# Layer-1 attention of a two-layer transformer block: the products with V of a pair of heads as one run, the auxiliary jobs in the other steps

## Chip, cores and metric

The kernel runs on one core of one Trainium2 chip. The metric is device time in microseconds (us), the median of several executions. Engines: PE is TensorE's matrix multiply, PEld its weight load, DVE is VectorE, ACT ScalarE, POOL GpSimd, SP SyncE, which here only issues DMAs.

## What is computed

The reference is a sequence of two pre-norm layers on x of shape (8, 512, 128): latent attention and a capacity-limited mixture of experts (layer 0), then attention and a top-2 mixture of experts (layer 1). The change touches the attention of layer 1 alone:

```
x = x + L0_attention(layernorm(x));  x = x + L0_moe(layernorm(x))
r = layernorm(x)                                   # layer 1, per batch of 512 tokens
cp = leaky_relu(r @ Wc.T + bc)                     # 128 columns q, 128 k, 1024 v
q, k: 16 heads of 8 columns;  v: 16 heads of 64 columns
attn = softmax(q @ k.T / sqrt(8))                  # not causal, 512 x 512 for each head
proj = leaky_relu(concat_heads(attn @ v) @ Wo.T + bo)
x = x + r + proj
x = x + L1_moe(layernorm(x))
```

## The kernel before, in words

`attention1` handles the 8 batches in a software pipeline written out by hand. One `time` is one batch of scores. It has 8 pairs of heads `p` (`PAIRS`), and each pair has 4 steps `v` (`TT`, one for each tile of 128 keys). A step is called (p, v) below. Every engine goes through the same nested loops over `time`, `p` and `v` in its own order, and the engines meet only through semaphores. Times -2 and -1 are a prologue, time 8 is the tail.

In a step PE does, in this order:
- `scores(s, v)`, line 1138: two bf16 products (both heads of the pair, 64 rows each) into `S`, which has one buffer. Each half waits until ACT has taken the exponential of the half before it.
- `maxima(m, pair, v)`, line 1149: two bf16 products for a later pair into `WORK` (two buffers), from which DVE's `reduce` (line 932) takes the row maxima.
- an auxiliary job, if the table `AUX` has one at (p, v). Its entries are (p, v, name, offset of the batch). All jobs write to the one PSUM tile `AX1`, and a job waits until the job before it has been evacuated (`aux_free`).
- `values(n)`, line 1163: for the key tile two steps back, V times the exponentials of both heads, in float32, 64 columns of the array each, into `O` (one buffer for each pair, over its four key tiles).

The jobs and who evacuates them: `XT` (transpose of the normalised x; DVE, line 971), `Q` and `K` (ACT line 1069, then DVE line 954), `VA0..3` and `VB0..3` (a token tile of the first or second half of the V columns; DVE adds the bias, line 942, and a step later does the leaky step `leaky_values` within SBUF, line 949), `MT0..3` (transposes of the split maxima; ACT, line 1060; SP then stores them as rows of `q_stack`), `SUM0..3` (sums of exponentials over the keys; DVE, line 977), `PJA` and `PJB` (output projection in two halves; chunks 0, 1 and 4, 5 are multiplied ahead of the job by `project`, chunks 2, 3 and 6, 7 in the job; PJB adds PJA's result by a product with the identity, line 1174; ACT lines 1075 and 1078, DVE line 980), and `PTR` (transpose back; DVE line 985 adds it to x, after which `statistics` prepares the last layer norm).

ACT's order in a step: at v = 2 first `keep` (line 1050, copies `O` of the pair before to `ctxT`; it waits for all four key tiles), then `exponent(s, v)` (line 1041, one activation for each head), then an evacuation, then the layer norm of a later batch at one pair. The exponentials go to a ring `PT` of 6 steps. DVE's order: `reduce`, the leaky step owed from the step before, `reciprocals` at v = 1 (it waits for a DMA), the evacuation. POOL adds pairs of key tiles of exponentials for `SUM` (`add_keys`, line 876, twice a pair), multiplies `ctxT` by the reciprocals (`normalise`, line 884), and splits maxima (lines 862 to 868). SP's queue is written out in a fixed order of restacking, storing sums, storing rows of maxima, folding sums and spreading reciprocals.

The few lines that set the order of the job on `AX1` and of the leaky step:

```
                    k = aux_turn[(name, b)]
                    ...
                    if k >= 1:
                        pe.wait_ge(aux_free, k)
```

Of the kernel before, what the change touches and what calls it, by code (L numbers as in the profile page):

```python
# [14 lines left out]
B = 8  # L15
TT = T // P
NT = B * TT
HEADS = 16
PAIRS = HEADS // 2
# [56 lines left out]
def attention0(nc, ctx, X, MV, RSTD, C, w, scratch, x_in):  # L76
# [17 lines left out]
    def sem(name):  # L94
        return ctx.enter_context(nc.semaphore(L + name))

    AUX = [(0, 1, "MT1", 0), (0, 2, "XT", 2), (1, 1, "CK", 2), (1, 2, "OT3", -1), (2, 0, "Q", 2), (2, 1, "MT2", 0),
           (2, 2, "CTX", -1), (3, 1, "K", 2), (3, 2, "OT0", 0), (4, 0, "OUT", -1), (4, 1, "MT3", 0), (4, 2, "V", 2),
# [3 lines left out]
    def aux_at(time, p, v):  # L102
        return [(n, time + off) for (pp, vv, n, off) in AUX if (pp, vv) == (p, v) and 0 <= time + off < B]

# [497 lines left out]
def attention1(nc, ctx, X, MV, RSTD, C, w, scratch, ffn_out):  # L602
# [6 lines left out]
    SLOTS = B * PAIRS  # L609
    GROUPS = SLOTS // 2  # L610
    RING = 6

    buffers = ExitStack()

    def sb(name, shape, dt=F32):
        return buffers.enter_context(nc.sbuf_tensor(L + name, shape, dt))
# [4 lines left out]
    def sem(name):  # L621
        return ctx.enter_context(nc.semaphore(L + name))

    AUX = [(0, 2, "SUM3", -1), (0, 3, "VB0", 0), (1, 0, "MT1", 0), (1, 1, "VB1", 0), (1, 3, "VB2", 0),
# [3 lines left out]
    TIMES = range(-2, B + 1)  # L628

    def aux_at(time, p, v):  # L630
        return [(n, time + off) for (pp, vv, n, off) in AUX if (pp, vv) == (p, v) and 0 <= time + off < B]

# [9 lines left out]
    def step_before(time, p, v):  # L642
        n = TT * (PAIRS * time + p) + v - 1
        return n // (TT * PAIRS), n // TT % PAIRS, n % TT
# [5 lines left out]
    def max_pair(time, p):  # L650
        return slot_at(time, p + 4) if p < 4 else slot_at(time + 1, p - 4)

    def group_after(s, slots):
        g = (s - slots) // 2
        return g if (s - slots) % 2 == 0 and 0 <= g < GROUPS else None

    with buffers:
        XN = sb("xn", [P, TT, D])
        XT = sb("xT", [P, 2, T])
# [8 lines left out]
        MT = sb("max_rows", [2 * PARTS, 2, 2, T], BF16)  # L668
        PT = sb("probs", [P, RING, 2, T])
        PS = sb("prob_sums", [P, 3, 2, 2, T])  # L670
# [67 lines left out]
        with nc.Block(no_gpsimd_drain=True) as block:  # L738
# [107 lines left out]
            def _(pool):  # L846
# [23 lines left out]
                def add_keys(s, c):  # L870
                    n = TT * s + 2 * c
                    if c == 0 and s >= 3:
                        g = (s - 3) // 2
                        pool.wait_ge(aux_full, aux_turn[(f"SUM{g % 4}", g // 4)] + 1)
                    pool.wait_ge(exp_done, 2 * (n + 2))
                    pool.tensor_tensor(PS[:, s % 3, c], PT[:, n % RING], PT[:, n % RING + 1], ALU.add)\  # L876
                        .then_inc(ps_done, 1)
# [28 lines left out]
            def _(dve):  # L906
                steps = [0]

                def combine(b):
                    xs = X[:, b * TT:(b + 1) * TT, :]  # L910
                    dve.wait_ge(ffn_in[b], 16)
                    dve.tensor_tensor(xs, xs, FF[:, b], ALU.add).then_inc(added, 1)
                    dve.wait_ge(added, b + 1)
                    norm.statistics(dve, X, b)
# [88 lines left out]
                for time in TIMES:  # L1003
                    for p in range(PAIRS):
                        s = PAIRS * time + p
                        if (time, p) == (-2, 7):
                            combine(1)
                            norm_coefficients(1)
                            for b in range(2, 5):
                                combine(b)  # L1010
                        if (time, p) == (-1, 1):
                            for b in range(5, B):
                                combine(b)
                        if (time, p) == (-1, 4):
                            norm_coefficients(2)
                        for v in range(TT):
                            pair = max_pair(time, p)
                            if pair is not None:
                                reduce(m, pair, v)
                                m += 1  # L1020
                            for name, b in aux_at(*step_before(time, p, v)):
                                if name[0] == "V":
                                    leaky_values(name, b)
                            if v == 1 and group_after(s, 3) is not None:
                                reciprocals(group_after(s, 3))
                            if (p, v) == (4, 3) and 0 <= time - 1 < B:
                                statistics(time - 1)
                            for name, b in aux_at(time, p, v):
                                evacuate(name, b)

            @block.scalar
            def _(act):
                def exponent(s, v):
                    n = TT * s + v
                    if n >= RING:
                        old = n - RING
                        act.wait_ge(pv_done, old + 1)
                        act.wait_ge(ps_done, old // 2 + 1)
                    for half in range(2):
                        act.wait_ge(s_full, 2 * n + half + 1)  # L1040
                        act.activation(PT[:, n % RING, half, :], S[:, half, :], ACT.Exp,  # L1041
                                       scale=scale).then_inc(exp_done, 1)
# [63 lines left out]
                for time in TIMES:  # L1106
                    for p in range(PAIRS):
                        for v in range(TT):
                            s, before = slot_at(time, p), slot_at(time, p - 1)
                            if v == 2 and before is not None:  # L1110
                                keep(before)
                            if s is not None:
                                exponent(s, v)
                            for name, b in aux_at(time, p, v):
                                evacuate(name, b)
                            if time == -2 and (p, v) == (7, 1):
                                norm.roots(act, 1)
                            if time == -1 and (p, v) == (2, 0):
                                norm.roots(act, 2)
                            if p == 3 and 0 <= time + 2 < B:  # L1120
                                layernorm(time + 2, v)
                            if (p, v) == (6, 1) and 0 <= time + 2 < B:
                                high_parts(time + 2)
                            if (p, v) == (7, 0) and 0 <= time + 2 < B:
                                middle_parts(time + 2)

            @block.tensor
            def _(pe):
# [24 lines left out]
                def values(n):  # L1153
                    s, kt = divmod(n, TT)
                    b, p = divmod(s, PAIRS)
                    if kt == 0 and s >= 1:
                        pe.wait_ge(ou_done, s)
                    if p % 4 == 0:
                        pe.wait_ge(leaky, leaky_turn[(f"V{'AB'[p // 4]}{kt}", b)] + 1)
                    pe.wait_ge(exp_done, 2 * n + 2)  # L1160
                    for half in range(2):
                        at = DV * (2 * p + half)
                        i = pe.matmul(O[DV * half:DV * half + DV, :], V[:, kt, at:at + DV], PT[:, n % RING, half, :],  # L1163
                                      start=(kt == 0), stop=(kt == TT - 1))
                    i.then_inc(pv_done, 1)
# [58 lines left out]
                for time in TIMES:  # L1224
                    for p in range(PAIRS):
                        for v in range(TT):
                            s, pair = slot_at(time, p), max_pair(time, p)
                            if s is not None:
                                scores(s, v)
                            if pair is not None:  # L1230
                                maxima(m, pair, v)
                                m += 1
                            if (p, v) == (3, 1) and 0 <= time - 1 < B:
                                pe.wait_ge(aux_free, aux_turn[("PJB", time - 1)])
                                project(time - 1, (4, 5), "PJB")
                            if (p, v) == (7, 2) and 0 <= time < B:
                                pe.wait_ge(aux_free, aux_turn[("PJA", time)])
                                project(time, (0, 1), "PJA")
                            for name, b in aux_at(time, p, v):
                                aux(name, b)  # L1240
                            n = TT * (PAIRS * time + p) + v - 2
                            if 0 <= n < TT * SLOTS:
                                values(n)


E = 8
# [655 lines left out]
```

## Time and profile before

| | us |
|---|---|
| median of 3 runs | 1689.0 (1688.07 to 1689.01) |
| the profiled execution, time | 1688.16 |
| the profiled execution, span | 1686.4 |
| PE busy over the span | 1298.9 |
| DVE, POOL, ACT busy over the span | 903.5, 807.1, 774.7 |
| scores of layer-1 attention, first start | 695.2 |
| values of layer-1 attention, last start | 1330.5 |

The rows below say, for each instruction or merged group of them: start in us from the beginning of the span, length, engine, line of the kernel, operation, output and inputs, count, and in brackets how long the engine had been idle and who released it. The length of a PE group includes the drain of its last product, so the pace of PE is read from start to start. A busy time is the sum over a window.

### The profile page before, as it was taken

To read this page: it belongs to the slowest core of one execution; us is meant where nothing else is said; L and a number is where in the kernel's file an instruction comes from. 1 tells how busy PE (TensorE), PEld (TensorE's weight loads), DVE (VectorE), ACT (ScalarE), POOL (GpSimd) and SP (SyncE) were. 2 spreads that over 40 slices of the span, in tenths; PEclk is the share of its full clock that TensorE was granted. 3 is DMA by queue.
4 is the path that set the end of the run, shared out by engine and by line. 5 is a ranking of instruction groups with operands and counts; after the bars stand their busy time and mean duration, and the time that the engine had idled before them with its cause. 6 is when DMAs were issued, how large, how long until landed. Compare 5 with 4: busy or idle time off the path is not lost. (4 is left out here: it accounts for less than half of the span.)

```text
span 1686.4 us, 24626 instructions
## 1 busy us (share of the span) xinstructions
PE 1298.9 (77%) x8170; PEld 595.0 (35%) x8202; DVE 903.5 (54%) x1562; ACT 774.7 (46%) x1507; POOL 807.1 (48%) x861
## 2 busy tenths in 40 slices
PE   3788898887408951899999999999999750068882
PEld 1334444443407840222222222222222240058882
DVE  3767776773502226777777777767776051012223
ACT  1476766665103331366656565666555320023331
POOL 4233333332073431367676666767666505734442
PEclk9999999998558975799999999999999855589997
DMA  4333333320044752213031314131310104136776
GB/s 110 58 97 96 96 93 87 85 52 2 1 135 130 209 157 56 57 28 84 27 84 28 83 28 84 38 85 45 66 28 28 40 1 124 50 110 189 195 196 181
DMA packets 144571, 140.85 MB, mean 84 GB/s; under 512 B 24112, under 2 KB 118768, under 8 KB 141392
## 3 DMA queue, kind: packets, MB, share of 16 engines
q1 hardware_dynamic: 129440, 120.89, 29.2%
q0 software_dynamic: 7104, 14.66, 2.5%
q10 hardware_dynamic: 7920, 3.93, 0.9%
q8 instruction: 60, 0.98, 0.2%
q14 instruction: 47, 0.39, 0.1%
HBM read 98.17 MB, written 40.47 MB: 82 GB/s over the span
## 5 line engine op out<-in xcount | busy, mean ns | idle before, releaser
L876 POOL TENSOR_TENSOR A_prob_sums<-A_probs 128x1024 f32<-128x1024 f32 x128 | 301.9, 2359 | 188.7 <-ACT A_probs L1041 165.5
L932 DVE TENSOR_REDUCE A_neg_max<-A_work 128x2 f32<-128x1024 f32 x256 | 311.9, 1221 | 123.3 <-PE A_work L1149 121.9
L1041 ACT ACTIVATE A_probs<-A_scores 128x512 f32<-128x512 f32 x512 | 277.7, 596 | 180.7 <-PE A_scores L1138 176.7
L1163 PE MATMUL A_o<-A_probs,A_v 128*64 128x512 f32 x1024 | 276.6, 619 | 2.4 <-ACT A_ctxT L1050 2.4
L1673 ACT ACTIVATE F_hT<-F_hp,F_w 128x256 f32<-128x256 f32 x252 | 105.2, 470 | 302.9 <-PE F_hp L1641 301.5
L422 ACT ACTIVATE A_probs<-A_scores 128x512 f32<-128x512 f32 (+1 forms) x384 | 179.6, 521 | 76.3 <-PE A_scores L497 76.2
L1733 POOL DMA_INDIRECT results<-F_ys,F_xs x126 | 121.3, 962 | 166.0 <-DVE F_ys L1696 145.0
L1630 PE MATMUL F_tp<-identf,F_xs 128*128 128x128 f32 x126 | 26.8, 298 | 175.3 <-DMA F_xs<-x_slots 175.2
L1149 PE MATMUL A_work<-k_stack,q_stack 48*128 48x512 bf16 x512 | 106.0, 394 | 35.5 <-DMA k_stack<-qk_scratch 30.3
L1641 PE MATMUL F_hp<-F_xsT,F_w 128*128 128x256 f32 x504 | 124.3, 391 | 0.0
L1651 PEld LDWEIGHTS F_yp<-F_w,F_hT 128*128 128x128 f32 x1008 | 122.6, 192 | 3.3
L1651 PE MATMUL F_yp<-F_w,F_hT 128*128 128x128 f32 x1008 | 122.7, 275 | 0.0
L333 DVE TENSOR_REDUCE A_neg_max<-A_work 128x8 f32<-128x1024 f32 x64 | 78.4, 1225 | 82.7 <-PE A_work L515 82.6
L1690 DVE TENSOR_TENSOR F_y_biased<-F_yp,F_b 128x256 f32<-128x256 f32 x63 | 26.7, 424 | 167.7 <-PE F_yp L1651 167.7
L1684 DVE COPY F_xsT<-F_tp 128x256 f32<-128x256 f32 x63 | 26.5, 421 | 154.6 <-PE F_tp L1630 153.2
L497 PE MATMUL A_scores<-q_stack,k_stack 64*128 64x512 bf16 (+3 forms) x512 | 97.1, 313 | 14.1 <-ACT A_probs L422 8.0
L1138 PE MATMUL A_scores<-q_stack,k_stack 64*128 64x512 bf16 x512 | 107.4, 388 | 0.0
L1723 POOL DMA_INDIRECT x_slots<-F_xn,F_slot x96 | 92.5, 964 | 29.6 <-issue 28.4
L1138 PEld LDWEIGHTS A_scores<-q_stack,k_stack 64*128 64x128 bf16 x512 | 29.5, 93 | 208.9 <-issue 111.4
L1163 PEld LDWEIGHTS A_o<-A_probs,A_v 128*64 128x64 f32 x1024 | 50.9, 135 | 143.7 <-issue 89.5
L297 POOL TENSOR_SCALAR_AFFINE_SELECT A_probs<-A_probs 128x256 f32<-128x256 f32 x64 | 26.0, 406 | 152.9 <-ACT A_probs L422 152.9
L1641 PEld LDWEIGHTS F_hp<-F_xsT,F_w 128*128 128x128 f32 x504 | 93.8, 196 | 11.4 <-DVE F_xsT L1684 0.4
(211 smaller groups left out, 1972.1 us busy)
## 6 DMA issues: line engine op xcount, KB each, us to landing
A_recip<-A_recips SPq DMA_DIRECT2D x64, 256.0 KB, 4.0
F_w<-in_L_ffn_w SPq DMA_DIRECT2D x63, 258.0 KB, 3.5
F_w<-in_L_ffn_w SPq DMA_DIRECT2D x63, 256.0 KB, 3.5
qk_scratch<-A_qk_parts SPq DMA_DIRECT2D x64, 192.0 KB, 3.1
k_stack<-qk_scratch SPq DMA_DIRECT2D x192, 64.0 KB
x_slots<-zero SPq DMA_DIRECT2D x16, 520.0 KB, 3.6
F_xs<-x_slots SPq DMA_DIRECT2D x63, 130.0 KB, 3.4
q_stack<-qk_scratch SPq DMA_DIRECT2D x32, 192.0 KB
```

The lines of the kernel that those rows point to most:

```text
L422: act.activation(PT[:, s % 4, half, at:at + width], S[:, half, 0:width], ACT.Exp, scale=scale).then_inc(exp_done, 1)
L497: i = pe.matmul(S[:, half, at:at + T - kt * P], KA[r:r + KZ, b % 2, p, kt * P:(kt + 1) * P], QA[r:r + KZ, b % 2, p, kt * P:T], start=True, ...
L876: pool.tensor_tensor(PS[:, s % 3, c], PT[:, n % RING], PT[:, n % RING + 1], ALU.add)\
L932: dve.tensor_reduce(M[:, g % 2, v, 2 * i:2 * i + 2], WORK[:, m % 2], AX.X, ALU.max, negate=True).then_inc(w_free, 1)
L1041: act.activation(PT[:, n % RING, half, :], S[:, half, :], ACT.Exp, scale=scale).then_inc(exp_done, 1)
L1138: pe.matmul(S[:, half, :], KA[r:r + KZ, b % 2, p, v * P:(v + 1) * P], QA[r:r + KZ, b % 2, p, :], start=True, stop=True).then_inc(s_full, 1)
L1149: i = pe.matmul(WORK[:, m % 2, half, :], QA[r:r + KQ, b % 2, p, v * P:(v + 1) * P], KA[r:r + KQ, b % 2, p, :], start=True, stop=True)
L1163: i = pe.matmul(O[DV * half:DV * half + DV, :], V[:, kt, at:at + DV], PT[:, n % RING, half, :], start=(kt == 0), stop=(kt == TT - 1))
L1641: i = pe.matmul(HP[:, 2 * u + half, a * TS:(a + 1) * TS], W1[:, m, c * P:(c + 1) * P], XST[:, u, :], start=True, stop=True)
L1651: i = pe.matmul(YP[:, u, s * P:(s + 1) * P], HT[:, u, c, s * P:(s + 1) * P], W2[:, m, c, :], start=(c == 0), stop=(c == HC - 1))
L1673: act.activation(HT[:, u, c, :], HP[:, 2 * u + c // 2, (c % 2) * TS:(c % 2 + 1) * TS], func, bias=W1[:, m, H + c:H + c + 1]).then_inc(h_do ...
L1733: pool.indirect_dma_start(ybuf, bass.IndirectOffsetOnAxis(ap=XS[:, m, c, D:D + 1].bitcast(U32), axis=0), YS[:, u, c, :], None).then_inc(y_ ...
```

## The change

It puts the four `values` of a pair together: in step v = 1 of the next pair, after scores and maxima, PE multiplies all four key tiles of the pair before in one run. The three other steps have no values any more. All auxiliary jobs but MT2 go to steps v = 0, 2 and 3, and some move by up to a few pairs or into the next batch (VA3 and PJA). The statistics of x move with PTR from (4, 3) to (6, 0), the layer norm of a later batch from pair 3 to pair 2, the early chunks of the projection from (3, 1) to (3, 0) and from (7, 2) to (7, 3).

```
+    BURST = 4
-    AUX = [(0, 2, "SUM3", -1), (0, 3, "VB0", 0), (1, 0, "MT1", 0), (1, 1, "VB1", 0), (1, 3, "VB2", 0),
-           (2, 1, "VB3", 0), (2, 2, "SUM0", 0), (2, 3, "MT2", 0), (3, 2, "PJB", -1), (4, 1, "PTR", -1),
-           (4, 2, "SUM1", 0), (4, 3, "MT3", 0), (5, 0, "XT", 2), (5, 1, "VA0", 1), (5, 2, "Q", 2), (5, 3, "VA1", 1),
-           (6, 0, "K", 2), (6, 1, "VA2", 1), (6, 2, "SUM2", 0), (6, 3, "MT0", 1), (7, 1, "VA3", 1), (7, 3, "PJA", 0)]
+    AUX = [(0, 0, "PJA", -1), (0, 2, "SUM3", -1), (0, 3, "VA3", 0), (1, 0, "MT1", 0), (1, 2, "VB0", 0), (1, 3, "VB1", 0),
+           (2, 0, "VB2", 0), (2, 1, "MT2", 0), (2, 2, "SUM0", 0), (2, 3, "VB3", 0), (3, 2, "PJB", -1), (3, 3, "XT", 2),
+           (4, 0, "Q", 2), (4, 2, "SUM1", 0), (4, 3, "MT3", 0), (5, 0, "K", 2), (5, 2, "PTR", -1), (5, 3, "VA0", 1),
+           (6, 0, "VA1", 1), (6, 2, "SUM2", 0), (6, 3, "MT0", 1), (7, 0, "VA2", 1)]
...
-                            if (p, v) == (4, 3) and 0 <= time - 1 < B:
+                            if (p, v) == (6, 0) and 0 <= time - 1 < B:
                                 statistics(time - 1)
...
-                            if p == 3 and 0 <= time + 2 < B:
+                            if p == 2 and 0 <= time + 2 < B:
                                 layernorm(time + 2, v)
...
-                            if (p, v) == (3, 1) and 0 <= time - 1 < B:
+                            if (p, v) == (3, 0) and 0 <= time - 1 < B:
                                 pe.wait_ge(aux_free, aux_turn[("PJB", time - 1)])
                                 project(time - 1, (4, 5), "PJB")
-                            if (p, v) == (7, 2) and 0 <= time < B:
+                            if (p, v) == (7, 3) and 0 <= time < B:
                                 pe.wait_ge(aux_free, aux_turn[("PJA", time)])
                                 project(time, (0, 1), "PJA")
                             for name, b in aux_at(time, p, v):
                                 aux(name, b)
-                            n = TT * (PAIRS * time + p) + v - 2
-                            if 0 <= n < TT * SLOTS:
-                                values(n)
+                            if v % BURST == 1:
+                                last = TT * (PAIRS * time + p) + v - 2
+                                for n in range(last - BURST + 1, last + 1):
+                                    if 0 <= n < TT * SLOTS:
+                                        values(n)
```

## Rows read from the trace of the kernel before

**Rows 1.** Busy time (and instructions) of each engine in one batch; granted clock, DMA share, GB/s
```profile
1028.00:1107.00 79.00, 78.63 (x389) 20.39 (x388) 59.12 (x69) 49.03 (x90) 54.58 (x43) 1.00 0.26 58
```

**Rows 2.** Timeline, the transposes of x (XT) of three batches in a row
```profile
901.34 0.66 PE L1197 MATMUL A_aux<-identf,A_xn 128*128 128x128 f32 x4
...
986.21 0.65 PE L1197 MATMUL A_aux<-identf,A_xn 128*128 128x128 f32 x4
...
1066.89 0.65 PE L1197 MATMUL A_aux<-identf,A_xn 128*128 128x128 f32 x4
```

**Rows 3.** Timeline, PE, ACT and DVE around steps (4, 2) and (4, 3)
```profile
1060.86 0.39 PE L1138 MATMUL A_scores<-q_stack,k_stack 64*128 64x512 bf16 x2
...
1060.98 0.60 ACT L1050 ACTIVATE A_ctxT<-A_o 128x512 f32<-128x512 f32 x1 [0.84 <-PE A_o L1163]
...
1061.40 1.93 PE L1215 MATMUL A_aux<-A_prob_sums,A_ones 128*32 128x512 f32 x16
1061.47 1.08 ACT L1041 ACTIVATE A_probs<-A_scores 128x512 f32<-128x512 f32 x2
...
1063.25 1.08 PE L1163 MATMUL A_o<-A_probs,A_v 128*64 128x512 f32 x4
1063.39 0.69 DVE L977 COPY A_sums<-A_aux 128x512 f32<-128x512 f32 x1 [0.66 <-PE A_aux L1215]
...
1064.27 0.39 PE L1138 MATMUL A_scores<-q_stack,k_stack 64*128 64x512 bf16 x2
...
1064.49 0.38 PE L1149 MATMUL A_work<-k_stack,q_stack 48*128 48x512 bf16 x2
...
1064.80 0.61 PE L1191 MATMUL A_aux<-identb,A_max_parts 128*6 128x128 bf16 x8
...
1065.34 1.08 PE L1163 MATMUL A_o<-A_probs,A_v 128*64 128x512 f32 x4
1065.74 1.00 ACT L1060 ACTIVATE A_max_rows<-A_aux 6x1024 bf16<-6x1024 bf16 x1
```

**Rows 4.** Timeline, a V job, the values behind it and its evacuation
```profile
1079.86 1.12 PE L1208 MATMUL A_aux<-A_w_c,A_xT 128*128 128x512 f32 x2
...
1080.92 1.08 PE L1163 MATMUL A_o<-A_probs,A_v 128*64 128x512 f32 x4
...
1081.03 0.69 DVE L942 TENSOR_TENSOR A_v<-A_aux,A_b_v 128x512 f32<-128x512 f32 x1
```

**Rows 5.** Timeline, PJB: two chunks, the identity product, values, DVE's last step
```profile
1051.57 1.98 PE L1172 MATMUL A_aux<-A_ctxT,A_w_oT 128*128 128x512 f32 x4
...
1053.39 1.02 PE L1174 MATMUL A_aux<-A_proj_a,identf 128*128 128x512 f32 x2
...
1054.34 1.08 PE L1163 MATMUL A_o<-A_probs,A_v 128*64 128x512 f32 x4
...
1055.08 0.69 DVE L980 TENSOR_TENSOR A_proj<-A_aux,A_proj 128x512 f32<-128x512 f32 x1 [2.17 <-ACT A_proj L1078]
```

**Rows 6.** Timeline of PE, end of the stage: three key tiles together, then SUM3
```profile
1328.35 2.80 PE L1163 MATMUL A_o<-A_probs,A_v 128*64 128x512 f32 x12
1331.07 1.07 PE L1215 MATMUL A_aux<-A_prob_sums,A_ones 128*32 128x512 f32 x8
```

**Rows 7.** Timeline, the leaky step of V beside POOL's sum, and alone
```profile
955.61 2.35 POOL L876 TENSOR_TENSOR A_prob_sums<-A_probs 128x1024 f32<-128x1024 f32 x1
956.06 2.45 DVE L949 SCALAR_TENSOR_TENSOR A_v<-A_v 128x512 f32<-128x512 f32 x1
...
1073.10 0.68 DVE L949 SCALAR_TENSOR_TENSOR A_v<-A_v 128x512 f32<-128x512 f32 x1
```

**Rows 8.** Busy times as in rows 1, first maxima to first scores
```profile
666.00:695.00 29.00, 22.68 (x56) 6.04 (x58) 22.41 (x24) 4.39 (x5) 5.11 (x6) 0.50 0.00 0
```

**Rows 9.** Busy times as in rows 1, in layer-0 attention
```profile
260.00:262.00 2.00, 1.52 (x8) 0.41 (x6) 1.66 (x4) 1.81 (x6) 0.41 (x1) 1.00 0.00 0
262.00:269.00 7.00, 6.39 (x37) 3.80 (x38) 4.25 (x10) 3.06 (x7) 1.73 (x5) 0.51 0.01 2
```

## The prediction

> **What bounds the kernel now.** I read the page first: its slices show TensorE busy almost without a break in layer-1 attention, about 700 to 1330 us. The window of one batch says it in numbers [rows 1]: PE 78.6 of 79 us at full granted clock, against DVE 59, ACT 49 and POOL 55. So this stage goes at the pace of PE's instruction order. The distance between the transposes of x of successive batches gives its beat [rows 2]: 80.7 us, with one interval of 84.9.
>
> The timeline then prices each PE group by the distance to the next group's start [rows 3, 4, 5]: scores 0.22, maxima 0.31 (0.54 a step together), one key tile of values 1.01, a V job 1.06, SUM 1.85, MT 0.54, two chunks of a projection 1.82 to 1.9, the identity product of PJB 0.95; the transposes XT and PTR come to 0.59 in the same way, and Q and K are V's shape. A batch has 32 steps: 32 x 0.54 + 32 x 1.01 = 49.5, and jobs 8 x 1.06 (V) + 2.1 (Q, K) + 4 x 1.85 + 4 x 0.54 + 1.2 + 8.5 (projections) = 29.9. That is 79.4 of the 80.7: before, PE waits only about 1.3 us a batch.
>
> **What the change saves.** At the stage's end the old kernel happens to run three key tiles back to back [rows 6]: 2.72 us, while three apart cost 3.03. A further tile inside a run thus costs 0.855 instead of 1.01 and four cost 3.58 instead of 4.04. That is 0.46 a pair, 3.7 a batch. The 24 steps (v = 0, 2, 3) now go scores, maxima, job with no values behind; step (7, 2) has no job. No instruction and no DMA is added, so PE's own work falls to 75.7 us a batch.
>
> **What the change uncovers.** There is one auxiliary PSUM tile: a job waits until the job before it has been evacuated. Before, 1.01 us of values lay behind every job and hid that. Now jobs sit in v = 2, 3 and 0 in a row with 0.54 us between them. Latencies, from start to start:
> - SUM: its copy starts 1.99 later and takes 0.69 [rows 3]; with about 0.06 to hand over, the tile is free at 2.74. PE is back at 1.85 + 0.54 = 2.39. It waits 0.35, four times a batch (before VA3, VB3, MT3, MT0): 1.4.
> - V: its evacuation starts 1.17 later and takes 0.69 [rows 4]: free at about 1.89, PE back at 1.60: 0.3, three times (VA3 before MT1, VB3 before the products of chunks 4 and 5, VA0 before VA1): 0.9.
> - MT: ACT starts on it 0.94 later and takes 1.00 [rows 3]. There two exponentials stood ahead; now MT itself comes later. Between 0.6 (the job's own length) and 0.94 I take 0.70: free at 1.76, PE back at 1.08: 0.68, twice (before K and VA2): 1.4. By the ends it is 1.2 to 1.8.
> - PJB before XT: DVE's last step starts 1.69 after the identity product (ACT's scaling lies between) and takes 0.69 [rows 5]: free at about 2.43, PE back at 0.95 + 0.54 = 1.49: 0.94. XT before Q: DVE's maximum of (3, 3) runs first (1.13 us a piece in the sequence), so the copy of XT starts 1.0 after XT: 0.6.
> - ACT in v = 2: it copies O only after the whole run, 0.12 after PE starts scores (p, 2), and its two exponentials follow at 0.61 and 1.09, each of 0.60 [rows 3]. The second scores of (p, 3) wait for 1.74. A job in (p, 2) covers that; at (7, 2) there is none (scores and maxima 0.45, so 1.3 lost), at (5, 2) PTR is short (0.6, and 0.25 more for VA0 behind PTR's addition). Together 2.1.
> - VB0 (1, 2), VB1 (1, 3), VB2 (2, 0), MT2 (2, 1), where DVE sets the pace. Count from the start of scores (1, 2). VB0 starts at 0.54, its evacuation (behind one maximum) at 1.79, so VB1 starts at 2.5. DVE then takes the maximum of (1, 3) to 3.5 and owes the leaky step of VB0 before it may evacuate VB1. [rows 7] shows that step twice: 0.68 alone, and 2.45 when POOL's sum of probabilities runs; it ended 0.55 after POOL did. POOL's sum for this step starts when its second exponential ends, 3.25, and takes 2.35. So the leaky step ends at about 6.1, VB1 is free at 6.8, and VB2, ready at 4.1, waits 2.7. Maximum and leaky step (alone this time) bring the evacuation of VB2 to 8.4 and its end to 9.1; MT2, ready at 8.4, waits 0.7. With 0.2 before VB1 and 0.15 at scores (1, 3) the stretch loses 3.8 us; were the leaky step never held, 1.9.
> - The leaky step of VA1 is met by POOL's multiplication at (6, 2), which delays SUM2's copy: 0.25.
>
> Sum of waits 1.4 + 0.9 + 1.4 + 0.94 + 0.6 + 2.1 + 3.8 + 0.25 = 11.4. A batch then takes 75.7 + 11.4 = 87.1 instead of 80.7: +6.4. Eight batches: +51. The first has no SUM3 and no projection, but then the exponentials of v = 2 wait uncovered as at (7, 2); the last lacks VA jobs, but without maxima PE is all the more behind ACT. I leave both at the same price.
>
> The rule of the Trainium skill, GPSIMD Engine Reference, Key points, is that GpSimd's SBUF interfaces are shared with VectorE, with contention for DVE instructions that have two SBUF inputs, as the leaky step does. The trace agrees (2.45 against 0.68); by the rule the stretch of VB0 to MT2 loses 3.8, without it 1.9, and the whole would be 15 us shorter.
>
> **What costs nothing.** The reciprocals stand in v = 1, where their DMA wait now falls into a run of 3.58 us, with DVE otherwise nearly idle. Of SP's queue only the order of release changes: MT2's rows are ready before SUM0's. Layer norm one pair earlier lies on ACT between exponentials, 8 x 0.48; if ACT lacked that room it would be 3.8 us a batch. Statistics (1.3 us of DVE) go to (6, 0), ahead of VA1's evacuation, with the run of (6, 1) as cover; next SUM2 would be late. Leaky steps of VA3 and VB3 end before kt = 3 of pair 0 and pair 4 is multiplied.
>
> **Edges.** Ahead of the first scores PE and DVE are each busy 22 of 29 us, and the clock is at half [rows 8]: sixteen maxima, four V jobs, XT, Q and K, which wait for each other in turn. XT moves into the DMA wait before that, and VA3 into the batch (there it is in the sum). At half clock a V job costs PE twice 1.06, and XT twice 0.59; a hand-over to DVE lies behind each. I estimate -3.5, between -2.0 (DVE's own 1.4 for VA3 and 0.7 for XT) and -4.5. The interval of 84.9 us holds a 4.2 us delay that began with held leaky steps; my count contains such meetings, so I take it off. If it comes again the result is 4 higher.
>
> The profiled execution took 1688.2 (span 1686.4), as the median of 1689.0 within 0.1%. 1688.2 + 51.2 - 3.5 - 4.2 = 1731.7: **1732 us**.
>
> **The rivals.**
> - *The waits don't appear, only the saving does.* For it: DVE and ACT are idle for 20 to 30 us of each 79 [rows 1], and could have evacuated by the time PE returns. Against it: the distances above are latencies of single jobs, not load. It gives 8 x -3.7 and -3.5: 1655. It decides if the added waits stay under 3.7 us a batch, against 10.1 forecast. 0.11. In between, within 0.2% of before: 0.04.
> - *DVE and POOL don't meet in the run of V jobs.* The waits shrink by 1.9 a batch: 1717. Their starts here lie within half a microsecond of a meeting, so 0.15.
> - *TensorE's clock falls.* In layer-0 attention PE was busy 1.52 of 2 us and then ran at 0.51 granted for 7 us [rows 9]. From VB1 to MT2 PE will be busy for hardly more than half of 6.6 us. One such fall a batch costs half of 6.8 us: 3.4, or 27 in all: 1759. 0.15.
> - The forecast itself: 0.55; its own range, by MT's ends, the odd 4 us and the edges, is 1717 to 1750.
>
> A sentence on the clock by itself: the Trainium skill, TensorE: Matmul & The Clock Gate, Part 1, says that the array drops to half rate when it has been idle, and by that rule the third rival's 1759 would be the time; the granted clock before [rows 9] agrees that it can fall in mid-stage.
>
> Faster is 0.11, within 0.2% (about what a measurement of this kernel can tell from no change) 0.04, slower 0.85. The range 1700 to 1765 leaves out the faster cases and a clock that falls for longer.
>
> **What the profile after would show.** Right: runs of values x16 of 3.58 us at v = 1; distances of 87 us between XT rows; PE idle before VB2 and MT2, released by DVE's A_v; ACT's wait behind O before scores (7, 3). The saving is wrong if a run takes 4.0. The waits are wrong if PE is idle under 4 us a batch. The forecast is too low if the clock row has dips between 700 and 1370 us, or if POOL's sums are late and exponentials wait for them.

## The result and the profile after

The changed kernel takes 1756.9 us (median of 4 runs, 1756.1 to 1759.8) against 1689.0: 4.0% slower, ratio 1.0404 with an interval of 1.0386 to 1.0422. The profiled execution took 1756.5 with a span of 1754.7, 68.3 more than before. The forecast was 1732 in a range of 1700 to 1765.

The window of one batch, again with its busy times, granted clock, DMA share and GB/s. Against [rows 1] PE has no less to do by this view (it counts the drain of each product), but spreads it over 87.8 us:

```profile
1065.00:1152.80 87.80, 80.00 (x402) 23.32 (x398) 60.27 (x69) 49.11 (x91) 58.13 (x43) 0.98 0.24 53
```

The transposes of x on the timeline, as in [rows 2]. Their distances are 89.97 and 87.80 us, and now each row has a wait for the evacuation of PJB (0.9 us forecast):

```profile
917.02 0.66 PE L1198 MATMUL A_aux<-identf,A_xn 128*128 128x128 f32 x4 [0.87 <-DVE A_proj L981]
...
1006.99 0.66 PE L1198 MATMUL A_aux<-identf,A_xn 128*128 128x128 f32 x4 [0.88 <-DVE A_proj L981]
...
1094.79 0.65 PE L1198 MATMUL A_aux<-identf,A_xn 128*128 128x128 f32 x4 [0.88 <-DVE A_proj L981]
```

PE's waits over the whole of layer-1 attention, from the list of waits (us in total, times, longest). Line numbers are one higher than before; L1209 is a V job, L1192 is MT, L1203 is Q or K. Before, the longest entry of this list was 2.6 us in total:

```profile
PE A_aux L1209 <- DVE A_v L943: 24.0, 22, 2.6
PE A_scores L1139 <- ACT A_probs L1042: 13.0, 21, 1.0
PE A_aux L1198 <- DVE A_proj L981: 4.4, 5, 0.9
PE A_aux L1192 <- DVE A_sums L978: 4.3, 15, 0.5
PE A_aux L1209 <- DVE A_sums L978: 4.1, 15, 0.3
PE A_aux L1203 <- DVE A_xT L972: 3.4, 6, 0.8
```

The stretch from (1, 2) to (2, 2) of one batch on the timeline, PE first, then DVE, then POOL:

```profile
1152.52 0.39 PE L1139 MATMUL A_scores<-q_stack,k_stack 64*128 64x512 bf16 x2
...
1155.04 1.12 PE L1209 MATMUL A_aux<-A_w_c,A_xT 128*128 128x512 f32 x2 [0.18 <-DVE A_v L943]
...
1159.33 1.12 PE L1209 MATMUL A_aux<-A_w_c,A_xT 128*128 128x512 f32 x2 [2.62 <-DVE A_v L943]
...
1161.66 1.01 PE L1192 MATMUL A_aux<-identb,A_max_parts 128*6 128x128 bf16 x8 [0.46 <-DVE A_v L943]
1162.61 6.06 PE L1164 MATMUL A_o<-A_probs,A_v 128*64 128x512 f32 x16
1168.60 0.39 PE L1139 MATMUL A_scores<-q_stack,k_stack 64*128 64x512 bf16 x2
```

```profile
1156.05 2.63 DVE L950 SCALAR_TENSOR_TENSOR A_v<-A_v 128x512 f32<-128x512 f32 x1
1158.60 0.68 DVE L943 TENSOR_TENSOR A_v<-A_aux,A_b_v 128x512 f32<-128x512 f32 x1
```

```profile
1155.78 2.35 POOL L877 TENSOR_TENSOR A_prob_sums<-A_probs 128x1024 f32<-128x1024 f32 x1 [2.96 <-ACT A_probs L1042]
```

The held leaky step (2.63 us, ending 0.55 after POOL's sum) keeps VB1's evacuation waiting until 1158.60, 6.08 us after the scores of (1, 2). The prediction had 6.1. What it did not have in its sum is in the run: x16 took 6.06 us instead of 3.65. The windows show why (the last but two figure is the granted clock):

```profile
1153.00:1160.70 7.70, 4.90 (x20) 1.32 (x18) 7.53 (x7) 4.14 (x9) 3.62 (x5) 1.00 0.60 125
1160.70:1167.50 6.80, 6.34 (x24) 2.21 (x22) 4.31 (x4) 2.87 (x5) 4.02 (x2) 0.50 0.29 53
```

After 7.7 us in which PE was busy for 4.9, TensorE went from 2.4 to 1.2 GHz for 6.8 us. In the stage there are 10 such falls of 3.4 or 6.8 us, 51 us in all; before there was one, of 3.4 us. (Both kernels also enter the stage at half clock. It ended 0.3 us after the first scores before, 10.2 us after them in the changed kernel; these are not counted as falls, here or in the table below.)

Where the 68.3 us lie, from the first scores and the last values of both traces: up to the first scores +1.3 (in it the new prologue, -3.9 from its first instruction on, and +5.2 ahead of it, in code that is unchanged); the first batch +6.6; batches 1 to 6 +46.1; the last +17.9; after the last values -3.6. The two parts in unchanged code are within what one execution differs from the next: over all 13 traces the attention's first instruction starts at 616.2 to 623.4 us, and 351.4 to 358.0 us follow the last values (e3 and e9, whose values differ, left out).

### The profile page after: what moved, and what is told of

Read it like the earlier page. It is cut to its first block and busy times, and to the rows that moved or that the text cites. A ratio compares the mean times of both kernels' runs of the same rounds, so it can differ in the third digit from the quotient of the medians.

```text
span 1754.7 us, 24652 instructions
## 1 busy us (share of the span) xinstructions
PE 1317.1 (75%) x8202; PEld 620.0 (35%) x8202; DVE 911.1 (52%) x1562; ACT 773.7 (44%) x1507; POOL 820.9 (47%) x861
## 5 line engine op out<-in xcount | busy, mean ns | idle before, releaser
L1164 PE MATMUL A_o<-A_probs,A_v 128*64 128x512 f32 x1024 | 244.6, 621 | 0.0
L1139 PE MATMUL A_scores<-q_stack,k_stack 64*128 64x512 bf16 x512 | 120.8, 398 | 16.1 <-ACT A_probs L1042 13.0
L1150 PE MATMUL A_work<-k_stack,q_stack 48*128 48x512 bf16 x512 | 113.8, 403 | 11.7 <-DVE A_neg_max L933 8.1
L1164 PEld LDWEIGHTS A_o<-A_probs,A_v 128*64 128x64 f32 x1024 | 70.4, 142 | 143.6 <-issue 130.1
L1051 ACT ACTIVATE A_ctxT<-A_o 128x512 f32<-128x512 f32 x64 | 38.2, 598 | 166.4 <-PE A_o L1164 166.4
L1209 PE MATMUL A_aux<-A_w_c,A_xT 128*128 128x512 f32 x128 | 79.9, 709 | 32.0 <-DVE A_v L943 24.2
```

What stands on the lines that cost most here:

```text
L1139: pe.matmul(S[:, half, :], KA[r:r + KZ, b % 2, p, v * P:(v + 1) * P], QA[r:r + KZ, b % 2, p, :], start=True, stop=True).then_inc(s_full, 1)
L1150: i = pe.matmul(WORK[:, m % 2, half, :], QA[r:r + KQ, b % 2, p, v * P:(v + 1) * P], KA[r:r + KQ, b % 2, p, :], start=True, stop=True)
```

## The experiments

A stretch is named by its first step and runs from scores to scores. Batch and stage times are from the one profiled execution of each kernel; the median is of all its timed runs. Runs of the kernel before beside these experiments spread over 1680 to 1706 us, so a few us are not told apart by the medians. The ratios are to those runs (medians 1691.8 for e1, e2, e3 and e6, 1688.6 for e4, e5, e7 and e8, 1696.2 for e9 to e11), not to the 1689.0 of the first line. The beat of a batch repeats to 0.1 us only where the clock falls alike and no odd interval as in [rows 2] comes in; batch 4 of the changed kernel is one with a short fall, that of e4 and e5 one with the longer of their two forms, so the range of batches 1 to 5 stands beside it.

| kernel | batch 4, us | batches 1 to 5, us | stage, us | half clock in stage, us | median, us | ratio to before (interval) |
|---|---|---|---|---|---|---|
| before | 80.7 | 80.7, once 84.9 | 635.3 | 3.4 | 1689.0 | |
| after | 87.8 | 87.8 to 90.7 | 706.0 | 51.2 | 1756.9 | 1.0404 (1.0386 to 1.0422) |
| e1_run_only | 95.5 | 95.4 to 96.9 | 745.8 | 64.9 | 1801.2 | 1.0655 (1.0581 to 1.0730) |
| e2_table_only | 84.0 | 84.0 to 85.7 | 662.3 | 6.8 | 1721.8 | 1.0176 (1.0117 to 1.0236) |
| e6_runs_of_2 | 85.4 | 85.3 to 85.5 | 674.4 | 0 | 1729.4 | 1.0211 (1.0151 to 1.0272) |
| e3_small_leaky | 86.1 | 86.1 to 89.1 | 703.1 | 54.6 | 1757.7 | 1.0394 (1.0330 to 1.0457) |
| e9_no_leaky | 84.7 | 84.7 | 675.0 | 13.7 | 1731.2 | 1.0214 (1.0170 to 1.0257) |
| e5_evac_first | 88.3 | 86.6 to 88.3 | 694.4 | 23.9 | 1745.5 | 1.0333 (1.0289 to 1.0377) |
| e4_copy_late | 89.8 | 87.7 to 89.9 | 704.5 | 44.4 | 1757.4 | 1.0414 (1.0371 to 1.0457) |
| e8_filled | 88.5 | 88.5 | 704.2 | 34.1 | 1756.4 | 1.0407 (1.0363 to 1.0452) |
| e7_mended | 88.5 | 86.8 to 88.6 | 696.8 | 30.7 | 1752.8 | 1.0394 (1.0348 to 1.0439) |
| e11_held_jobs | 80.2 | 80.2, once 85.9 | 633.9 | 3.4 | 1695.0 | 1.0015 (0.9985 to 1.0045) |
| e10_held | 80.9 | 80.9, twice 85.0 and 86.5 | 642.7 | 6.8 | 1701.7 | 1.0047 (1.0017 to 1.0077) |

### The run alone

The edit, on the kernel before:

```
+    BURST = 4
...
-                            n = TT * (PAIRS * time + p) + v - 2
-                            if 0 <= n < TT * SLOTS:
-                                values(n)
+                            if v % BURST == 1:
+                                last = TT * (PAIRS * time + p) + v - 2
+                                for n in range(last - BURST + 1, last + 1):
+                                    if 0 <= n < TT * SLOTS:
+                                        values(n)
```

> The kernel before with the run of four key tiles at v = 1, and the old table of jobs. My theory (jobs that lost the values behind them wait for the one auxiliary tile): PE's work falls by 3.7 us a batch as in the change, but the waits differ, because the old table has six jobs in step v = 1, ahead of the run, where their evacuation is covered. Waits by the prediction's distances: four SUM-to-next 0.35 each, VB0 to MT1 0.3, (1, 2) without a job 1.3, XT to VA0 0.5, Q to VA1 1.1, VA1 to K 0.6, K's and others 0.7: about 6 us a batch, no stretch of V jobs in which DVE sets the pace. A batch near 82 us instead of 80.7, and with the last batch 1695 to 1710 us, granted clock without a fall in the middle batches. Rival (the run itself is what costs, by starving ACT and DVE for 3.6 us, whatever the table): as slow as the change, 1745 to 1760 us.

Both theories missed: 1801 us, slower than the change. The timeline of PE from (3, 3) on shows what was left out:

```profile
1120.31 0.39 PE L1139 MATMUL A_scores<-q_stack,k_stack 64*128 64x512 bf16 x2
...
1122.40 0.79 PE L1139 MATMUL A_scores<-q_stack,k_stack 64*128 64x512 bf16 x2 [1.48 <-ACT A_probs L1042]
...
1124.05 1.09 PE L1139 MATMUL A_scores<-q_stack,k_stack 64*128 64x512 bf16 x2 [0.64 <-ACT A_probs L1042]
...
1125.49 1.11 PE L1221 MATMUL A_aux<-identf,A_proj 128*128 128x128 f32 x4
1126.54 5.85 PE L1164 MATMUL A_o<-A_probs,A_v 128*64 128x512 f32 x16
```

Scores have one buffer. From scores to their exponential 0.50 us pass and from there to the next scores 0.65, so a step without values and without a job takes at least 1.15 where PE has 0.45 to do, and more where ACT is late. In the old table (0, 0), (1, 2), (2, 0), (3, 0), (3, 3), (4, 0) and (7, 0) are such steps; those seven alone lost 7.6 us in batch 4, and PE's waits and the slow clock together came to 20 (95.5 less the 75.7 of PE's own work). The clock fell too, in every batch. So the new table is not what harms the run. It mends it: the jobs go where ACT needs them.

### The table alone, and runs of two

The edit of e2 puts the old three lines of `values(n)` back into the changed kernel; that of e6 is:

```
-    BURST = 4
+    BURST = 2
```

> The change with its values spread over the four steps again (one key tile a step, two steps back), so the new table of jobs alone. My theory: with 1.01 us of values behind each job again nearly all evacuations are covered; only VB0, VB1, VB2, MT2 in four steps in a row still outrun DVE, for 1 to 3 us a batch. A batch of 80.5 to 83 us; with the 3.9 us that the new table saved ahead of the first scores, 1680 to 1705 us. Rival (the table is bad by itself, for instance its order of DVE and POOL work): 1730 us or more.

> The change with runs of two key tiles, at v = 1 and v = 3, instead of four at v = 1. My theory: PE saves 16 x 0.155 = 2.5 us a batch instead of 3.7; the jobs at v = 3 are covered again by 1.87 us of values (VA3, VB3, MT3, VA0, MT0, XT before the next), those at v = 2 are not. Waits left about 6.4 us a batch, so 83 to 84 us a batch; the last batch suffers less. 1703 to 1722 us. Rival (waits are set by DVE's load and not by what lies behind each job): near the change, 1745 us or more.

The table alone gives 1722, over its range of 1680 to 1705 but far under the rival's 1730 and more in its stage (662 us against 706). Of its 4.7 us of waits a batch VB1, VB2 and VB3 lose 2.5, the values at (1, 1) 0.6 (they wait for VA3's leaky step), and MT0 0.9. PE's waits in that stretch on the timeline:

```profile
1045.11 1.12 PE L1209 MATMUL A_aux<-A_w_c,A_xT 128*128 128x512 f32 x2 [1.18 <-DVE A_v L943]
...
1048.54 1.13 PE L1209 MATMUL A_aux<-A_w_c,A_xT 128*128 128x512 f32 x2 [0.75 <-DVE A_v L943]
```

So the table costs 3.4 us a batch by itself, and adding the run on top costs another 3.8 in batch 4: it takes 3.7 from PE's work and puts 7.5 of waits and slow clock in their place (in batches with the longer fall, 9.5). Runs of two lie near 85.4, a little over the 83 to 84 forecast and at 1729 above its range; the clock never falls there once it is up, 11 us into the stage. Cover behind the jobs is what counts, as the theory says; only its sizes were short (1.5 before VB1, and 1.1 before MT0, where the 0.35 of a SUM was expected). No run gives the jobs a second tile, or the scores a second buffer, which would test the same from the other side.

### DVE's leaky step and POOL

The edit of e3:

```
-                    of = V[:, t, half * T:(half + 1) * T]
+                    of = V[:, t, half * T:half * T + 8]
```

> The change, with the leaky step of V done on 8 of the 512 columns only (the other columns of V stay without the leaky function). My theory: DVE's debt of leaky steps, held by POOL's sums, makes the 14 to 16 us stretch from (1, 2) to (2, 2). Without it the hand count gives 10.4 for the stretch, and PE no longer idles long enough there for its clock to fall: -3.7 us in batches where the stretch was 14.1 and -5.7 where it was 16.1; all other stretches the same. In all -32 to -45, so 1712 to 1725 us. Rival (the two V jobs' evacuation behind the maxima does it, or POOL does not matter): less than -15.

The median did not move. The timeline of DVE and that of POOL in the same stretch tell why:

```profile
1063.47 2.10 DVE L950 SCALAR_TENSOR_TENSOR A_v<-A_v 128x8 f32<-128x8 f32 x1
...
1067.23 0.15 DVE L950 SCALAR_TENSOR_TENSOR A_v<-A_v 128x8 f32<-128x8 f32 x1
```

```profile
1063.21 2.34 POOL L877 TENSOR_TENSOR A_prob_sums<-A_probs 128x1024 f32<-128x1024 f32 x1 [3.08 <-ACT A_probs L1042]
```

Eight columns take 0.15 us when alone and 2.10 beside POOL, to the end of POOL's instruction (1065.55). It is a hold and no slowing, and the stretch of batch 4 came down only from 14.1 to 12.3; in the other batches, each with a fall of the clock, it is 13.6 to 15.0. The last batch took 4.1 us more than in the changed kernel. To take it away the instruction has to go, which is e9 (V without its leaky function):

```
-                            for name, b in aux_at(*step_before(time, p, v)):
-                                if name[0] == "V":
-                                    leaky_values(name, b)
...
-                        pe.wait_ge(leaky, leaky_turn[(f"V{'AB'[p // 4]}{kt}", b)] + 1)
+                        pe.wait_ge(aux_free, aux_turn[(f"V{'AB'[p // 4]}{kt}", b)] + 1)
```

> The change with the leaky step of V left out altogether (V is used with its bias but without the leaky function), products with V wait for the evacuation instead. After e3, where even 8 columns were held for 2.1 us until POOL's sum ended, my theory is that the hold, not the amount of DVE work, makes the long stretch. With no instruction to be held: VB2 waits only for VB1's evacuation (0.3), MT2 for VB2's (0.3); the stretch from (1, 2) to (2, 2) falls to 10.0 to 10.6 us, without a fall of the clock, and MT0 no longer waits. A batch near 83.8 us, in all 1715 to 1726 us. Rival (DVE's maxima or ACT would hold the stretch anyway): stretch of 12 or more, 1740 us or more.

The stretch is 10.9 us in every batch, without a fall of the clock up to the last batch, and the median is 1731, 5 over its range and far under the rival's 1740. On PE's timeline VB2's wait is 0.24, and MT2 now waits for POOL's split of the maxima, which the forecast of 10.0 to 10.6 lacked:

```profile
1045.12 1.12 PE L1206 MATMUL A_aux<-A_w_c,A_xT 128*128 128x512 f32 x2 [0.24 <-DVE A_v L943]
...
1047.47 0.61 PE L1189 MATMUL A_aux<-identb,A_max_parts 128*6 128x128 bf16 x8 [0.69 <-POOL A_max_parts L869]
```

This settles that the leaky step makes that stretch long: 14.1 to 16.2 us with it, 10.9 without. Not all of the difference is the hold, since the step's own 0.67 us each time and the falls of the clock are gone as well. It also leaves 84.7 us a batch, still 4 over before, which are the single waits.

e5 keeps the step and puts it behind the evacuation:

```
-                            for name, b in aux_at(*step_before(time, p, v)):
-                                if name[0] == "V":
-                                    leaky_values(name, b)
...
                             for name, b in aux_at(time, p, v):
                                 evacuate(name, b)
+                            for name, b in aux_at(*step_before(time, p, v)):
+                                if name[0] == "V":
+                                    leaky_values(name, b)
```

> The change, with DVE's owed leaky step behind the evacuation of the step instead of ahead of it. My theory: VB1 is evacuated at 3.65 to 4.4 (counted from the scores of (1, 2)) instead of 6.1 to 6.8, so VB2 starts 2.4 us earlier; the held leaky step then delays VB2's evacuation instead, and MT2 waits 1.9 instead of 0.7. The stretch is 1.1 us shorter, and more if the clock falls less: 1735 to 1750 us. Rival (the hold is not in the way, PE waits for the maxima or for ACT there): unchanged, 1755 to 1760.

1745 us, as the theory had it: VB2 waits 0.3, MT2 1.9, the stretch is 12.1 or, with a fall of the clock, 13.8. But the leaky step moved behind the evacuation is met by POOL at (6, 2) as well, and there MT0 waits 0.8 more.

### The copy of O, the clock, and both mended

The edit of e4, in ACT's loop:

```
-                            if v == 2 and before is not None:
-                                keep(before)
                             if s is not None:
                                 exponent(s, v)
+                            if v == 2 and before is not None:
+                                keep(before)
```

> The change, with ACT's copy of O in v = 2 behind the two exponentials of the step instead of ahead of them. My theory: where no job or a short one stands in v = 2 the second scores of v = 3 wait for ACT; that wait shrinks by 0.49 us at (7, 2) and at (5, 2), and at most of the pairs of the first and last batch: -1 us a batch, -10 in all: 1744 to 1752 us. Rival (PE waits there for something else, or the run now waits for the copy): within 2 us of the change, or slower.

The rival holds: 1757 us, and (7, 2) gives back 0.1 us (1.16 instead of 1.26). The copy starts 0.12 after the scores and takes 0.49, so it ends at 0.61, while the exponential could not start before 0.50 anyway. What PE waits for at (7, 2) is the one buffer of the scores, as in e1.

The edit of e8, in `maxima`:

```
-                    for half in range(2):
+                    for half in 4 * [0, 1] if (pair % PAIRS, v) in ((6, 0), (6, 1)) else (0, 1):
```

> The change, with the two maxima products of steps (2, 0) and (2, 1) done four times over instead of once (same operands, same result; no part of the output changes). PE has 0.7 us more work in each of these steps, where it otherwise waits for DVE's evacuation of VB1 and VB2. Theory that the granted clock falls because PE idles there and that this costs 0.8 us (one fall of 3.4 us) or 2.9 (6.8 us) a batch: if the filling keeps the clock up, the stretch from (1, 2) to (2, 2) is 13.2 to 13.6 in all batches, 5 to 12 us less in all. Rival (the filling doesn't reach far enough, or the clock isn't what makes 14.1 and 16.1): the stretch is unchanged or up to 0.7 longer, same time or up to 6 us more.

The median is the same, but the trace bears on the price of the clock. In batch 6 it did not fall, and there the stretch on PE's timeline is 13.27 us, as the theory had it, although VB2 still waits for DVE:

```profile
1236.27 0.39 PE L1139 MATMUL A_scores<-q_stack,k_stack 64*128 64x512 bf16 x2
...
1243.08 1.13 PE L1209 MATMUL A_aux<-A_w_c,A_xT 128*128 128x512 f32 x2 [1.97 <-DVE A_v L943]
...
1245.41 0.61 PE L1192 MATMUL A_aux<-identb,A_max_parts 128*6 128x128 bf16 x8
1245.95 3.65 PE L1164 MATMUL A_o<-A_probs,A_v 128*64 128x512 f32 x16
1249.54 0.39 PE L1139 MATMUL A_scores<-q_stack,k_stack 64*128 64x512 bf16 x2
```

In the seven other batches one fall of 3.4 us came, and the stretch is 14.7 to 14.8: 1.5 more for a fall, with the added products in it. At full clock the added products cost nothing (MT2 starts 9.14 after the scores of (1, 2), as in the change); at half clock they delay it by up to 1.5. That, and a last batch with four falls (93.2 us, 90.4 in the change), took back most of what the missing 6.8 us falls gave.

e7 holds both moves and changes the table:

```
-(0, 3, "VA3", 0) ... (1, 2, "VB0", 0), (1, 3, "VB1", 0)
+(0, 3, "VB0", 0) ... (1, 2, "VB1", 0), (7, 2, "VA3", 1)
```

> The change with both moves above (copy of O behind the exponentials, owed leaky step behind the evacuation) and VA3 in (7, 2), VB0 in (0, 3), VB1 in (1, 2), no job in (1, 3), so that only two V jobs follow each other in four steps. My theory: (7, 2) wait gone (1.3 to 0.3), stretch (1, 2) to (2, 2) from 14.1 or 16.1 down to 12 to 13 without a long fall of the clock, 0.5 at (5, 2). 3.5 to 5 us a batch in all: 1715 to 1732 us, still slower than before, since 7 us of waits a batch are left against 3.7 saved. Rival (the waits just move on to the next job): 1740 us or more.

1753 us, so the rival holds. The held step (now VB1's) only delays MT2 (2.6 us) instead of VB2, the empty step (1, 3) loses 0.8, and the clock falls in the run again.

### Looking for a version that beats both

The kernel before waits only 1.4 us a batch, so there is little to win but switches that hide nothing. In the kernel before, key tiles are held back one step (two at (7, 2)) where no evacuation loses its cover. This is e11; e10 also has (2, 3) and (6, 3) in `HELD`:

```
+    HELD = ((3, 2), (7, 2), (7, 3))
+    held = []
...
                             if 0 <= n < TT * SLOTS:
-                                values(n)
+                                held.append(n)
+                            if (p, v) not in HELD:
+                                for n in held:
+                                    values(n)
+                                held.clear()
```

> As e10, but only (3, 2), (7, 2) and (7, 3) are held back, where the step is long enough for ACT without its values. 3 x 0.155 = 0.47 us a batch, nothing given back: 3 to 4 us less than before. Rival: not below before.

> The kernel before, with the key tile of five steps a batch, (2, 3), (3, 2), (6, 3), (7, 2) and (7, 3), held back and multiplied in the next step together with that step's own (three in a row at (0, 0)); table unchanged. These are steps whose job is followed by a step without a job, or by chunks of the same projection, so no evacuation loses its cover. My theory: 5 x 0.155 = 0.8 us of PE a batch saved, 0.1 to 0.2 given back where scores wait for the exponentials behind MT: 4 to 6 us in all, 1683 to 1685 where before is 1689. Rival (any values taken from behind a job cost more than they save): 1690 us or more.

Three tiles in a row at (0, 0) of e11 on PE's timeline, 2.73 us to the next scores:

```profile
1097.80 2.79 PE L1165 MATMUL A_o<-A_probs,A_v 128*64 128x512 f32 x12
1100.53 0.39 PE L1140 MATMUL A_scores<-q_stack,k_stack 64*128 64x512 bf16 x2
```

In the trace a batch of e11 takes 80.21 us instead of 80.68, the 0.47 expected. The medians don't resolve it: the ratio 1.0015 has 1 in its interval, so it is not shown to be faster. e10 is at 80.85 and slower by 0.5%: behind MT the next scores come too early for ACT and 0.6 us is lost twice, more than the two saved switches. Most of its 7 us more in the stage are odd intervals, though, of 85.0 us in batch 1 and 86.5 in batch 3 (84.9 in batch 3 before). So of both kernels, and of all versions that ran, none is shown to beat the one before.

## Why the prediction was right, and where it was short

**The saving.** Right. A run of four took 3.587 us from start to next start (3.58 predicted). With it PE's own work is 75.7 a batch, by the same prices as in the prediction; that leaves 12.1 of batch 4's 87.8 for waits and slow clock, where 11.4 were forecast for waits alone.

**The waits, stretch by stretch.** The prediction's prices and waits, added up for each stretch (four times 0.54, a run of 3.58, the jobs, the waits), against batch 4 of the trace, which has its fall of the clock in the second:

```
from       (0,2)  (1,2)  (2,2)  (3,2)  (4,2)  (5,2)  (6,2)  (7,2)
forecast    9.8   13.2   11.2   11.8   10.2    9.6   10.5   10.8
measured   10.1   14.1   11.2   11.7   10.2    9.6   10.2   10.8
```

The single waits agree as well: 0.34 behind SUM (0.35), 0.31 behind V (0.3), 0.63 behind MT (0.68), 0.94 and 0.60 at XT and Q (0.94, 0.6). One term did not come: the 0.25 for the leaky step of VA1 at (6, 2), where the wait behind SUM2 is 0.34 like the others. This is what the forecast lived on: latencies between single instructions, from rows of before, and the question what lies behind each job. The rival that only the saving appears fell: the added waits, 10.7 a batch with the slow clock, were three times its limit of 3.7. The rival without a meeting of DVE and POOL fell too, and e9, which also saves the step's own time, priced it at 3.2 to 5.2 us a batch instead of 1.9, since the fall of the clock hangs on the same hold. The rule of the Trainium skill, SBUF — State Buffer, SBUF: two separate sides, is that the port pair of DVE and GpSimd is an exclusive lock for the whole instruction; e3's 8 columns in 2.10 us agree.

**The clock: the first part of the miss.** It stood among the rivals at 0.15 and outside the sum, though the prediction itself named the 6.6 us of half-idle PE. It came in all eight batches. Against 13.2 without it the stretch was longer by 0.8 (three batches), by 2.1 to 3.0 (five): 15 us in all, and 1.6 and 1.7 for falls in batch 1 and at (4, 1) of the last. The rival's 27 was too high, since a good part of each fall lies in time in which PE waits anyway. These 18 us stand against the 25 by which the forecast fell short. They are read off the stretches, and the 13.2 is borne out: MT2 started 9.1 to 9.8 us after the scores of (1, 2) (9.1 in the forecast; later where the clock had fallen before it), and at full clock MT2 and the run take 4.1 more; e8 has 13.27 in its one batch without a fall. Other kernels show both forms too, with one fall of 3.4 us and without: e5 and e7 13.8 and 12.1.

The measured time lies in the stated range, but outside the 1717 to 1750 that the forecast itself had; it is the allowance for the clock that holds it. That the rival's 1759 came within 2 us is in part luck, since it charged 27 for the clock and nothing for the last batch.

**The last batch: the second part.** The step that failed is "I leave both at the same price". It cost 17.9 instead of 6.4; less the 3.8 of its two falls that is 8 too few in the sum. (The first part and this one make 26; the edges and the rest of the batches take 1 off again.) Its last four pairs have no maxima, so PE has 0.32 us in a step where the single buffer of scores needs 1.15, and with the values in one run nothing fills the rest: from (4, 0) on PE waits 9.8 us by its own prices, where the sum has 5.3. Another 1.8 are only a shift: between the first scores and the last values of that batch lie 36 key tiles with runs, 34 without (28 and 30 in the first batch). The last 1.4 or so are not placed. PE's timeline at (5, 3) to (6, 1) and the run:

```profile
1378.08 0.88 PE L1139 MATMUL A_scores<-q_stack,k_stack 64*128 64x512 bf16 x2 [0.28 <-ACT A_probs L1042]
1379.33 0.78 PE L1139 MATMUL A_scores<-q_stack,k_stack 64*128 64x512 bf16 x2 [0.37 <-ACT A_probs L1042]
1380.47 0.87 PE L1139 MATMUL A_scores<-q_stack,k_stack 64*128 64x512 bf16 x2 [0.36 <-ACT A_probs L1042]
1381.28 3.65 PE L1164 MATMUL A_o<-A_probs,A_v 128*64 128x512 f32 x16
```

The first batch cost 6.6, of which 2.3 is the clock; the shift of two tiles makes it 1.8 cheaper than a middle one.

**The reason given for (7, 2).** Its size was right (1.3), its reason was not: the late copy of O is not what PE waits for (e4).

**The edges.** From the attention's first instruction to the first scores the changed kernel took 75.1 us instead of 79.0, 3.9 less (3.5 predicted), 2.6 of it behind the first maxima. That the new order did it is not shown: e11, with the old table and a granted clock of 0.69 ahead of the scores instead of 0.50, took 75.1 too, and the old table ranges from 75.1 to 80.6 in four traces, the new one from 74.7 to 78.6 in nine. The odd interval of 84.9 us did not come back in the changed kernel; e11, with the old table, shows one of 85.9 in the same batch, and e10 two. What starts it is open. The 5.2 us ahead of the stage lie in unchanged code.

## What to carry to other kernels

Before work is gathered into a run, ask what it was hiding where it stood: here 1.01 us behind each job covered an evacuation of one PSUM tile and an exponential of another, and was worth more than the 0.15 us of switching that the run saved. Price that cover by the distance from a producer's start to the release of its buffer, one job at a time; busy shares (DVE 59 of 79 us) said that there was room, and there was none in the right place. Where the new order leaves the main engine half idle for several us, put the fall of its clock into the sum and not beside it.

## What the runs showed of the hardware

- The leaky step, a DVE instruction that takes both inputs from SBUF, waited for POOL's running instruction to end, whatever its own size: 8 columns 0.15 us alone, 2.10 beside a sum of 2.34; 512 columns 0.67 alone, 2.63 beside one of 2.35.
- TensorE fell from full clock to half after 7.7 us with PE busy 4.9, for 3.4 or 6.8 us at a time, and in some batches mostly after the wait was over: the run behind it took 6.06 instead of 3.65 us. In e6, where the longest wait of that stretch is 1.5 us, it did not fall there; in e5, where it is 1.9, it fell in three batches of eight.
- A fall costs less than half its length where PE also waits: 0.8 us and 1.5 us for 3.4 (after, e8), 2.1 to 3.0 for 6.8. Where it fell on the run of values the whole half was lost, 1.7 for 3.4 (e5, e7).
- PE saves 0.15 us for each float32 product group of the values (four products of 128x64 by 512 columns) that follows its like instead of standing alone: four in a row 3.587, three 2.73, one 1.01.
